# Projection and routing of a mixture-of-experts block in a new order of rounds

**Profiler page.** How to read it: one execution, slowest core, us unless ns; L and a number is a source line. 1 busy time by engine, 2 the same in 40 slices (tenths; PEclk the granted TensorE clock), 3 DMA queues, 4 the chain that set the end, 5 groups by cost and what they waited for, 6 DMA issues and landing times. The chain is left out here.

```text
span 1859.5 us, 32091 instructions
## 1 busy us (share of the span) xinstructions
PE 1617.1 (87%) x9382; PEld 801.8 (43%) x9383; DVE 1274.7 (69%) x2358; ACT 1002.7 (54%) x1696; POOL 259.9 (14%) x427
## 2 busy tenths in 40 slices
PE   5039989969995999999999999999986819999997
PEld 5036656635552223323232323233225716666775
DVE  4879999835552988888888888898834732333333
ACT  3179999924442477767776777677771302212221
POOL 0021111113343000000000000000003651222222
PEclk9569999989996799999999999999997859999999
DMA  3020110024647332232222222233213431111110
GB/s 96 0 79 13 45 43 20 18 69 154 224 168 171 48 73 75 75 76 74 75 74 73 69 71 67 70 71 74 52 29 119 162 140 48 44 47 51 51 51 15
DMA packets 156267, 138.28 MB, mean 74 GB/s; under 512 B 73774, under 2 KB 129775, under 8 KB 156144
## 3 DMA queue, kind: packets, MB, share of 16 engines
q1 hardware_dynamic: 150096, 121.92, 23.9%
q0 software_dynamic: 5072, 14.77, 2.2%
q10 hardware_dynamic: 976, 0.24, 0.1%
HBM read 88.16 MB, written 49.23 MB: 74 GB/s over the span
## 5 line engine op out<-in xcount | busy, mean ns | idle before, releaser
L1262 DVE TENSOR_REDUCE at_mx<-at_pmx 128x1 f32<-128x512 f32 x1024 | 646.9, 681 | 78.3 <-PE at_pmx L1334 77.2
L1249 ACT ACTIVATE at_p<-at_pst 128x512 f32<-128x512 f32 x1024 | 539.3, 601 | 253.5 <-PE at_pst L1353 242.1
L1334 PE MATMUL at_pmx<-at_k,at_q 96*128 96x512 bf16 x1024 | 400.8, 393 | 17.8 <-DMA at_k<-scratch_ks 16.1
L1353 PE MATMUL at_pst<-at_q,at_k 99*128 99x512 bf16 x1024 | 352.5, 381 | 12.1 <-ACT at_p L1249 11.8
L1363 PE MATMUL at_pacc<-at_p,at_v 128*32 128x512 f32 x2048 | 272.7, 604 | 0.9 <-ACT at_p L1249 0.7
L1334 PEld LDWEIGHTS at_pmx<-at_k,at_q 96*128 96x128 bf16 x1024 | 99.8, 97 | 274.5 <-DVE at_mx L1262 196.2
L533 ACT ACTIVATE ws_A<-ws_steps,par_beta,par_alpha 128x672 f32<-128x672 bf16 (+2 forms) x256 | 200.1, 855 | 4.5 <-issue 3.4
L623 DVE TENSOR_TENSOR ws_AT<-ws_pA,ws_hitT 128x768 f32<-128x768 f32 (+1 forms) x192 | 180.3, 950 | 16.5 <-PE ws_pA L682 15.5
L682 PE MATMUL ws_pA<-ident,ws_A 128*128 128x128 f32 x1088 | 148.6, 282 | 24.2 <-ACT ws_A L533 21.5
L1834 ACT ACTIVATE ex_h<-ex_pH 128x1024 f32<-128x1024 f32 x39 | 40.0, 1024 | 240.1 <-PE ex_pH L1889 240.1
L1353 PEld LDWEIGHTS at_pst<-at_q,at_k 99*128 99x128 bf16 x1024 | 99.4, 98 | 159.5 <-ACT at_p L1249 96.6
(11 more groups left out here) (237 smaller groups left out, 1659.3 us busy)
## 6 DMA issues: line engine op xcount, KB each, us to landing
w<-in_L_ffn_w SPq DMA_DIRECT2D x32, 512.0 KB, 4.9
at_q<-scratch_qs SPq DMA_DIRECT2D x192, 64.0 KB, 2.9
at_k<-scratch_ks SPq DMA_DIRECT2D x192, 64.0 KB, 2.9
scratch_v<-gp_v SPq DMA_DIRECT2D x8, 1024.0 KB, 5.7
at_v<-scratch_v SPq DMA_DIRECT2D x32, 256.0 KB, 3.6
scratch_qs<-gp_split SPq DMA_DIRECT2D x16, 384.0 KB, 2.6
scratch_ks<-gp_split SPq DMA_DIRECT2D x16, 384.0 KB, 3.4
ex_res<-scratch_routed SPq DMA_DIRECT2D x39, 130.0 KB, 2.4
```

Source lines behind the costliest of these rows:

```text
L1249: a.activation(pt[k // 2 % 4][:, k % 2, :], pst[bank(k)][:], ACT.Exp).then_inc(exped, 1)
L1262: v.reduce_max(mx[u % 2][:, m // 2, m % 2:m % 2 + 1], pmx[bank(m)][:], AX.X).then_inc(red, 1)
L1334: nc.tensor.matmul(pmx[bank(m)][:], qst[u][0:ROWS, h, nt * P:(nt + 1) * P], kst[u][0:ROWS, h, kh * HALF:(kh + 1) * HALF], start=True, stop ...
L1353: nc.tensor.matmul(pst[bank(k)][:], kst[u][:, h, t * P:(t + 1) * P], qst[u][:, h, p * HALF:(p + 1) * HALF], start=True, stop=True).then_in ...
```

**Timings so far.**

| what | us |
|---|---|
| median of 3 runs | 1863.35 (1863.27 to 1864.64) |
| profiled execution, its own time | 1861.23 |
| profiled execution, its span | 1859.5 |
| TensorE busy over the span | 1617.1 (87%) |
| VectorE busy | 1274.7 (69%) |
| ScalarE busy | 1002.7 (54%) |
| GpSimd busy | 259.9 (14%) |
| TensorE clock granted, mean, as a share of full speed | 0.936 |

**Reference program.**

```python
x = L0_attn_x                                        # (4, 1024, 256): 4096 tokens of 256
x = layernorm(x + wave_attention(x, ...))            # kept as y0
# second layer
x = x + msa(layernorm(x, ln1_w, ln1_b), w_qkv) @ w_proj      # Y is the attention output before w_proj
n = layernorm(x) * ln2_w + ln2_b
logits = n @ gate_w + gate_b                         # 8 experts
one_hot = one_hot(argmax(logits))
moe = sum_e one_hot[e] * (gelu(n @ w1[e]) @ w2[e])   # hidden width 1024
x = layernorm(y0 + (x + moe))
```

**Change tried.**

- The first chunk of `Y` and `y0` is loaded inside the attention block, and that block no longer waits for the last stores of `Y`; the load that needs them waits instead.
- The chunks are 7 of 4 tiles and 2 of 2 tiles. The loops are written out.
- TensorE's order is project chunk i, gate chunk i-2, turn chunk i+1, turn the normalised rows of chunk i-1, count chunk i-2.
- ScalarE takes the square root of the variance and writes the normalised rows straight into the buffer that is scattered. VectorE takes the reciprocal and the sum `y0 + x`. GpSimd is left with the row numbers and the scatters. The ring of row buffers has 4 places instead of 3, `x2` has 2.
- The padding rows are stored by plain DMAs at a row number read from memory, 4 from SyncE's queue and 4 from ScalarE's.
- The table for the experts is computed in fewer steps (14 VectorE instructions in place of 25), not shown in the diff below.

The core of the diff:

```diff
+        first_in = sb(top, "first_y", [P, 4, C]), sb(top, "first_y0", [P, 4, C])
+        first_loaded = sem("pg_y_in"), [sem(f"pg_y0_in{i}") for i in range(2)]
+        yn, y_out = [sb(top, f"at_yn{i}", [P, 8, 2, 2 * DK]) for i in range(2)], [sem(f"at_y_out{i}") for i in range(2)]
...
+            per_batch = H // 2 // RING
+            for n in range(2):
+                sp.wait_ge(y_out[n], 32 * per_batch)
+            chunk = slice(0, first_in[0].shape[1] * P)
+            sp.dma_start(first_in[0][:], dr["Y"][chunk, :].rearrange("(t p) c -> p t c", p=P)).then_inc(first_loaded[0], 16)
+            sp.dma_start(first_in[1][:], dr["y0"][chunk, :].rearrange("(t p) c -> p t c", p=P)).then_inc(first_loaded[1][0], 16)
             store_y(UNITS - 1, UNITS // RING - 1, RING - 1)
             for n in range(2):
-                sp.wait_ge(y_out[n], 32 * (UNITS // RING))
+                sp.wait_ge(y_out[n], 32 * per_batch * (B - 1))
...
+    SIZES = [4] * (TILES // 4 - 1) + [2, 2]
+    FIRST = [sum(SIZES[:i]) for i in range(len(SIZES) + 1)]
+    CHUNKS = len(SIZES)
+    T = max(SIZES)
     N = T * P
-    CHUNKS = TOKENS // N
...
+        return d[FIRST[i] * P:FIRST[i + 1] * P, :].rearrange("(t p) c -> p t c", p=P)
+    def sends(i):
+        return 16 * sum(SIZES[c] for c in range(i % RING, i + 1, RING))
+    def rounds():
+        for i in range(CHUNKS + 2):
+            yield (i if i < CHUNKS else None), (i - 1 if 0 < i <= CHUNKS else None), (i - 2 if i >= 2 else None)
     with nc.Block() as block, nc.allow_non_contiguous_dma(reason="per-channel vectors"):
         @block.sync
         def _(sp):
...
+            for i in range(1, CHUNKS):
+                sp.wait_ge(turned, i)
+                if FIRST[i] == (B - 1) * BT:
+                    for s, n in y_out:
+                        sp.wait_ge(s, n)
+                sp.dma_start(yc[:, 0:SIZES[i], :], tokens(dr["Y"], i)).then_inc(y_in, 16)
+                if i >= 2:
                     sp.wait_ge(summed, i - 1)
...
+                sp.dma_start(y0[i % 2][:, 0:SIZES[i], :], tokens(dr["y0"], i)).then_inc(y0_in[i % 2], 16)
+            sp.wait_ge(consts, CONSTS)
+            sp.wait_ge(padded, 1)
+            for e in range(0, E, 2):
+                row = sp.value_load(pad[0:1, e:e + 1], min_val=0, max_val=E * REGION - P)
+                sp.dma_start(dr["routed"][bass.ds(row, P), :], padrow[:]).then_inc(pads_sent[0], 16)
+            sp.wait_ge(pads_sent[0], E // 2 * 16)
...
+            def number(i):
+                if i >= RING:
+                    pool.wait_ge(sent[i % RING], sends(i - RING))
+                for t in range(SIZES[i]):
+                    g.iota(rows[i % RING][:, t, 2 * C:2 * C + 1].bitcast(I32), pattern=[[1, 1]],
+                           base=(FIRST[i] + t) * P, channel_multiplier=1).then_inc(numbered, 1)
             def send(i):
                 pool.wait_ge(placed, i + 1)
...
+                pool.wait_ge(summed, i + 1)
+                pool.wait_ge(n2d, FIRST[i + 1])
+                pool.wait_ge(numbered, FIRST[i + 1])
+                for t in range(SIZES[i]):
+                    s = FIRST[i] + t
+                    pool.indirect_dma_start(out=dr["routed"], out_offset=bass.IndirectOffsetOnAxis(ap=slot[:, s:s + 1], axis=0),
+                                            in_=rows[i % RING][:, t, :], in_offset=None).then_inc(sent[i % RING], 16)
+            for i in range(RING):
+                number(i)
             for i in range(CHUNKS):
...
-                g.tensor_tensor(rs[:], ve[:], power[:], ALU.pow).then_inc(inv, 1)
...
-                g.tensor_tensor(rows[:, mine_, C:2 * C], x2[:], y0[:, i % 2 * T:(i % 2 + 1) * T, :], ALU.add).then_inc(summed, 1)
...
-                                        in_=padrow[:], in_offset=None).then_inc(pads_sent, 16)
...
-            pool.wait_ge(pads_sent, E * 16)
+                send(i)
+                if i and i - 1 + RING < CHUNKS:
+                    number(i - 1 + RING)
+            for i in range(CHUNKS - RING, CHUNKS):
+                pool.wait_ge(sent[i % RING], sends(i))
...
+            def scale(i):
+                a.wait_ge(nT, i + 1)
+                if i:
+                    a.wait_ge(gated, i)
+                for k in range(KC):
+                    a.activation(zT[:, k, 0:SIZES[i] * P], pN[:, k, 0:SIZES[i] * P], ACT.Identity, bias=ln_b[:, k:k + 1],
+                                 scale=ln_w[:, k:k + 1]).then_inc(zd, 1)
+            def deviation(i):
+                a.wait_ge(consts, CONSTS)
+                a.wait_ge(aggred, FIRST[i + 1])
+                if i:
+                    a.wait_ge(inv, i * INV)
+                a.activation(root[:, 0:SIZES[i]], mv[:, 0:SIZES[i], 1], ACT.Sqrt, bias=eps[:, 0:1]).then_inc(rooted, 1)
+            def normalise(i):
+                a.wait_ge(inv, i * INV + INV)
+                if i >= RING:
+                    a.wait_ge(nT, i - RING + 1)
+                    a.wait_ge(sent[i % RING], sends(i - RING))
+                for t in range(SIZES[i]):
+                    a.activation(rows[i % RING][:, t, 0:C], x2[i % 2][:, t, :], ACT.Identity, bias=shift[:, t:t + 1],
+                                 scale=rs[:, t:t + 1]).then_inc(n2d, 1)
             turn_out(0)
...
+            for i, prev, pp in rounds():
+                if i is not None and i + 1 < CHUNKS:
                     turn_out(i + 1)
                 if prev is not None:
...
-                    a.copy(rows[:, bass.ds(prev % RING * T, T), 0:C], nc2[:]).then_inc(kept, 1)
...
+                    scale(prev)
+                if i is not None:
+                    deviation(i)
+                    normalise(i)
+            a.wait_ge(consts, CONSTS)
+            a.wait_ge(padded, 1)
+            for e in range(1, E, 2):
+                row = a.value_load(pad[0:1, e:e + 1], min_val=0, max_val=E * REGION - P)
+                a.dma_start(dr["routed"][bass.ds(row, P), :], padrow[:]).then_inc(pads_sent[1], 16)
+            a.wait_ge(pads_sent[1], E // 2 * 16)
...
+            def add(i):
+                n = SIZES[i]
+                dve.wait_ge(outed, i + 1)
+                dve.wait_ge(y0_in[i % 2], (i // 2 + 1) * 16)
+                if i >= 2:
+                    dve.wait_ge(n2d, FIRST[i - 1])
+                    dve.wait_ge(summed, i - 1)
+                v.tensor_tensor(x2[i % 2][:, 0:n, :], pO[:, 0:n, :], y0[i % 2][:, 0:n, :], ALU.add).then_inc(added, 1)
+            def spread(i):
+                n = SIZES[i]
+                dve.wait_ge(added, i + 1)
+                for t in range(n):
+                    v.bn_stats(st[:, t, :], x2[i % 2][:, t, :]).then_inc(stats, 1)
+                dve.wait_ge(stats, FIRST[i + 1])
+                v.tensor_copy(seen[:], st[:, n - 1, 0:1]).then_inc(waited, 1)
+                if i:
+                    dve.wait_ge(rooted, i)
+                for t in range(n):
+                    v.bn_aggr(mv[:, t, :], st[:, t, :]).then_inc(aggred, 1)
+            def invert(i):
+                n = SIZES[i]
+                dve.wait_ge(rooted, i + 1)
+                if i:
+                    dve.wait_ge(n2d, FIRST[i])
+                v.reciprocal(rs[:, 0:n], root[:, 0:n]).then_inc(inv, 1)
+                dve.wait_ge(inv, i * INV + 1)
+                v.scalar_tensor_tensor(out=shift[:, 0:n], in0=mv[:, 0:n, 0], scalar=-1.0, in1=rs[:, 0:n], op0=ALU.mult, op1=ALU.mult).then_inc(inv, 1)
+            def keep(i):
+                n = SIZES[i]
+                if i >= RING:
+                    dve.wait_ge(sent[i % RING], sends(i - RING))
+                v.tensor_tensor(rows[i % RING][:, 0:n, C:2 * C], x2[i % 2][:, 0:n, :], y0[i % 2][:, 0:n, :], ALU.add).then_inc(summed, 1)
+            for i, prev, pp in rounds():
                 if i is not None:
...
+                    add(i)
+                if pp is not None:
+                    route_chunk(pp)
                 if i is not None:
...
-                        v.tensor_scalar(nc2[:, t, :], x2[:, t, :], mv[:, t, 0:1], rs[:, t:t + 1],
-                                        ALU.subtract, ALU.mult).then_inc(n2d, 1)
+                    spread(i)
                 if pp is not None:
                     place_chunk(pp, ROUTE)
...
+                if i is not None:
+                    invert(i)
+                    keep(i)
...
-            v.tensor_scalar(padf[:], next_[:], lane[:], None, ALU.add).then_inc(padded, 1)
...
-            v.tensor_copy(pad[:], padf[:]).then_inc(padded, 1)
...
+            v.tensor_copy(pad[:], next_[0:1, :]).then_inc(padded, 1)
...
             turn(0)
...
+            for i, prev, pp in rounds():
                 if i is not None:
...
+                    project(i)
+                if pp is not None:
+                    gate(pp)
+                if i is not None and i + 1 < CHUNKS:
                     turn(i + 1)
                 if prev is not None:
...
+                    turn_n(prev)
                 if pp is not None:
...
+                    count(pp)
```

(164 more changed lines are left out.)

134 lines of the change are left out of this document (21 added, 113 removed).

**After the run.** The edit saved 2.2% of the run time.

The kernel after the change takes 1823.78 us (median of 4 runs, 1822.94 to 1824.96), against 1863.99 us before in the same comparison (1863.27 to 1865.26). The ratio is 0.978, with a 95% interval of 0.9765 to 0.9795: 40 us less. The predicted time was 1831 us with a range of 1822 to 1840 us.

What follows compares the result with a forecast made beforehand. The prediction took the 133 us block from the last store of Y to the experts as all on the path; gains 5.3 + 9 + 5 + 13 = 32 us gave 1831 us, range 1822 to 1840.

Steps and rivals of the forecast that it cites:

- The term for the rounds: Projection rounds between attention and experts: gate wait goes, full round 9.7 us; gain 10 us, less 1 for extra half round.
- The start: Last store of Y to TensorE's first transpose: with the first chunk loaded earlier, 1.8 us instead of 7.1; gain 5.3 us.
- The last chunk: Last projection's start to last slots, 25.8 us: two tiles instead of four shorten each serial step; gain about 5 us.
- Scatters and padding: Block's end after the last slots: fewer tiles to scatter, padding on two queues, about 9 us instead of 22.7; gain 13.
- The named way to end slower: Rounds become a serial ScalarE-VectorE chain, tables reloaded every round: 16 us each, 1878 us; chance of slower by over 0.2% 0.03.

**Why the time came out at 1824 us, and which terms of the sum missed.**

The prediction named the block between attention and experts as the place, put all of it on the path, and added its gains to 32 us. The block lost 39.2 us.

**Main cause: the rounds, 20.2 of 39.2 us. They need the gate's new place and the rest of the change together.** From the first to the eighth projection the block went from 74.3 to 54.1 us. Before, TensorE's round of 10.6 us held a wait of 1.34 us for ScalarE ahead of the gate, and behind it the projection ran with a clock granted at 0.57 in its first half and 0.78 in its second, between the two levels of 1.2 and 2.4 GHz: its 16 matmuls took 5.39 us. The projection behind the gate, in two stretches of the kernel before:

```profile
1479.55:1482.00 2.45, 2.45 (x9) 1.98 (x9) 1.20 (x3) 0.00 (x0) 1.65 (x3) 0.57 0.29 110
1482.00:1484.90 2.90, 2.90 (x13) 2.40 (x12) 2.80 (x6) 0.00 (x0) 2.13 (x5) 0.78 0.00 0
```

After, TensorE waits for nothing in three of the five middle rounds and is granted 1.00 (2.4 GHz) in all five; the same matmuls take 3.72 us and the round 7.43 us. Of the 3.2 us that a round lost, 1.7 are the projection at full clock, 1.3 the wait, 0.1 the gate. With the gate put back behind the count, and everything else as changed, the wait came back as 1.25 us, the clock fell to 0.52 behind it, and the five middle rounds took 53.8 us instead of 38.8. With the gate moved in the old kernel and nothing else, they took 53.8 us too (55.1 before). There the loop of VectorE, 11 us with GpSimd's inverse deviation and sum in it, became the limit: TensorE stood idle for up to 3.35 us in a round. So the gate's place alone gives these rounds 1.4 us, the rest of the change alone 1.4 us as well, and both together 16.3 us. Which part of that rest shortens VectorE's loop was not measured by itself; in the trace it is the work that left GpSimd and VectorE. By the Trainium skill, page "TensorE: Matmul & The Clock Gate", Part 1, a monitor passes half or all of the clock's pulses by how busy TensorE has lately been; the trace agrees with the two levels (0.50 to 0.52 in some stretches, 1.00 in others).

**The term for the rounds was mis-sized.** The prediction took 10 us. Of these, 5 us were for the second round, and it gave 5.3 us (from the second to the third projection 11.98 us before, 6.73 after). Nothing was put down for the first round, and it took 1.4 us more: its projection ran for 6.57 us instead of 5.17. The other 5 us were for the five middle rounds at 9.7 us each, and these gave 16.3 us. The mechanism, that the wait goes, was right. Three things were missed in the size. The projection's slow clock went with the wait, 1.7 us a round. VectorE did not become nearly as full as TensorE: its busy time in a round fell from 8.4 to 6.3 us, because the scaling (1.4 us) left it and GpSimd's sum, beside which one instruction of 0.17 us had lasted 2.25 us, is gone, while its own sum added 1.2 us. And the round of 10.61 us that was taken as the measure was the shortest of the five, which took 55.1 us. The trace of before held the clue to the clock: the same 16 matmuls took 3.72 us in the second round and 5.39 us in later ones, and the granted clock was 0.81 in the middle of a stretch in which TensorE was 88% busy. That price should have been in the sum.

**Not every wait brings the fall.** With count and gate side by side ahead of the projection, but fed from an earlier round, the clock stayed at 1.00 and the rounds at 7.42 us for two rounds, until a wait for scatters broke the next one open; so it is not the mere distance between the short matmuls. But in the changed kernel TensorE waited 1.60 us for a load behind the gate, and the clock stayed at 1.00. With the padding back on GpSimd the same load cost a wait of 0.90 us, and the clock stood at 0.50 in the 2 us behind it, in which the same 8 transposes took 1.97 us instead of 1.09:

```profile
1443.75 1.09 PE L1744 MATMUL pg_pY<-ident,first_y 128*128 128x128 f32 x8 [1.60 <-DMA first_y<-scratch_Y]
```

```profile
1442.99 1.97 PE L1741 MATMUL pg_pY<-ident,first_y 128*128 128x128 f32 x8 [0.90 <-DMA first_y<-scratch_Y]
```

So the length of a wait alone does not tell whether the clock falls behind it; what decides it no run here shows. Shown is that the wait ahead of the gate went with the fall in every middle round, and that the fall went with it.

**The start was right.** 5.3 us were forecast, from a first transpose 1.8 us after the last store's issue; it came after 1.7 us, and the first projection gained 6.2 us.

**The last chunk missed.** The prediction gave 5 us for splitting the last chunk of four tiles into two of two, less 1 us for the extra half round. The stretch from the eighth projection to the last slots lost 0.9 us, and with the last chunk left whole the kernel took 1824.3 us against 1823.8: the split is worth nothing that can be measured. The step that was left out is what the gate two chunks behind does to the last chain: with the gate put back this chain is 3.6 us shorter. The split then makes the slots 2.1 us later and gives that back in the scatters. At the end TensorE runs at a clock of 0.50, as before.

**Scatters and padding were nearly right.** 13 us were forecast (the prediction's own ends, 22.7 and 9 us, give 13.7) and 11.7 measured: the block ends 11.1 us after the last slots, not 9. The padding's stores were issued in 4.6 and 5.3 us on the two queues, as estimated with 5 to 6, but the queues began 1.6 and 2.4 us after the slots, and this was not in the sum. Behind the last issue 3.5 us pass to the end of the block; the DMA engines are busy for 0.93 or more of each microsecond from 1481 to 1487 us. With the padding back on GpSimd the block ended 7.7 us later and the kernel took 1830.3 us.

The named way to end slower did not come: ScalarE loads its table for the square root once (1.28 us), not in each round, and it is busy for 4.7 us of a round of 7.4.

So the time fell at the low edge of the range because the rounds gave twice their forecast, 11 us more, while the last chunk and the scatters fell short by 5.4 us together. That the time stayed inside the range was in part luck: without those two misses it would have been some 1818 us, by the same numbers. What stays open is why the kernel with the gate put back varies: its four runs took 1836.5 to 1846.2 us. The trace is of the fastest, 13.4 us above the changed kernel's profiled run, with 14.7 us more in the block; for the slower three no trace shows where their time went.

**What to carry to other kernels.**

When a wait sits in TensorE's round, its price is the wait and, where the granted clock falls behind it, the slower matmuls after it (here 1.3 and 1.7 us a round): compare the duration of the same matmuls in an undisturbed round before the sum is made. A skew by one more chunk takes such a wait away, but look at the other engines' loops first: where two loops are equally long, shortening either alone gives next to nothing (here 1.4 us in five rounds), and both have to be shortened together (16.3 us). A padding or other plain store at the end of a stage is best kept off the queue that already issues the last scatters (7.7 us here).

**What the runs showed of the hardware that was not expected.**

- A wait of 1.25 us among short matmuls was followed by a granted clock of 0.52 and by projections of 5.2 to 6.6 us in every middle round; the same short matmuls without the wait were not followed by any fall in the two rounds that had them side by side. Yet a wait of 1.60 us behind the gate of the changed kernel was not followed by a fall, and one of 0.90 us at the same place in another run was.
- VectorE and GpSimd hold each other up in both directions. With the gate moved in the old kernel, a VectorE product of 32 columns lasted 2.27 us beside GpSimd's sum of 1024 columns, and 0.19 us without it. After the change the first scatter of a chunk takes 2.0 to 2.2 us in place of 0.96 us while VectorE adds 1024 columns of two operands in SBUF (1.46 us beside 512 columns), as the timeline of the kernel after shows:

```profile
1432.38 1.22 DVE L1691 TENSOR_TENSOR pg_rows<-pg_x,pg_y 128x1024 f32<-128x1024 f32 x1
1432.45 1.98 POOL L1552 DMA_INDIRECT scratch_routed<-pg_rows,pg_slot  x1 [2.18 <-DVE pg_slot L1649]
```

  By the Trainium skill, page "SBUF — State Buffer", section "SBUF: two separate sides", the two engines share one pair of ports as an exclusive lock, and the loser blocks for the whole instruction. The product that waits agrees with that: it ends 0.06 us after GpSimd's sum. The scatter's issue is longer by 1.0 us where 1.15 us of the addition were left to run. That fits such a lock too, but by the Trainium skill, the same page, section "Who interferes with whom", a `tensor_tensor` such as this addition did not stall a DMA. The measurement differs from that: 1.98 us in place of 0.96.
